# A 64-sample audio tower on one core: order of the first loads, leftovers one sample further, second logits between halves of a layer

**Profiler page.** One profiled execution on the slowest core, in us unless ns is written; L12 is line 12 of the kernel. 1 busy time (PEld: TensorE's weight loads), 2 busy tenths in 40 slices (PEclk: granted clock), 3 DMA queues, 4 the chain that ended last, 5 costly groups with the idle time before them and its releaser, 6 DMA issues. The chain is left out here.

```text
span 969.7 us, 35416 instructions
## 1 busy us (share of the span) xinstructions
PE 918.6 (95%) x12660; PEld 668.5 (69%) x12660; DVE 704.9 (73%) x1984; ACT 638.6 (66%) x1214; POOL 518.5 (53%) x815
## 2 busy tenths in 40 slices
PE   8799987999798999999999998999999999979998
PEld 3355665777576888888888884666666666658887
DVE  4677657777666677878878778888888888975553
ACT  1355666888657577877778775777777777734444
POOL 0001016888583677787878876465555556462110
PEclk7899988999999999999999999999999999989999
DMA  6715000000000000000000000000000000000001
GB/s 131 197 34 130 1 1 1 2 0 0 2 1 1 3 3 2 0 0 0 0 0 0 1 3 1 2 2 0 0 0 0 0 0 0 2 2 19 22 22 28
DMA packets 10529, 14.82 MB, mean 15 GB/s; under 512 B 8832, under 2 KB 9088, under 8 KB 9536
## 3 DMA queue, kind: packets, MB, share of 16 engines
q1 hardware_dynamic: 10336, 13.56, 5.8%
q10 hardware_dynamic: 128, 0.39, 0.1%
HBM read 11.85 MB, written 2.10 MB: 14 GB/s over the span
## 5 line engine op out<-in xcount | busy, mean ns | idle before, releaser
L1892 ACT ACTIVATE e_hid<-ps,cst 128x512 f32<-128x512 f32 x256 | 155.0, 688 | 53.1 <-PE ps L1654 53.0
L1590 POOL TENSOR_TENSOR e_acc<-e_acc,e_part 128x512 f32<-128x512 f32 x96 | 122.2, 1273 | 34.6 <-DVE e_part L1820 27.7
L1666 PEld LDWEIGHTS ps<-ew,e_hid 128*64 128x64 f32 x4096 | 124.8, 138 | 21.9 <-issue 10.4
L1666 PE MATMUL ps<-ew,e_hid 128*64 128x64 f32 x4096 | 133.8, 224 | 0.0
L1654 PE MATMUL ps<-e_xs,ew 64*128 64x256 f32 x1024 | 128.1, 389 | 0.7 <-ACT e_hid L1892 0.7
L1820 DVE TENSOR_TENSOR e_part<-ps,e_wt 128x512 f32<-128x512 f32 x128 | 86.7, 687 | 44.9 <-PE ps L1666 41.6
L1654 PEld LDWEIGHTS ps<-e_xs,ew 64*128 64x128 f32 x1024 | 93.5, 186 | 16.2 <-issue 2.6
L2097 POOL TENSOR_TENSOR a_sum<-a_part 128x256 f32<-128x256 f32 x64 | 46.7, 729 | 90.0 <-DVE a_part L2207 90.0
L2167 PEld LDWEIGHTS ps<-cst,a_ex 128*128 128x128 f32 x512 | 55.8, 141 | 50.4 <-issue 50.4
L2196 DVE TENSOR_REDUCE a_rmax<-ps 128x8 f32<-128x1024 f32 x64 | 78.1, 1220 | 16.5 <-PE ps L2159 15.3
L2199 DVE TENSOR_TENSOR a_diff<-ps,a_rmax 128x1024 f32<-128x1024 f32 x64 | 78.3, 1224 | 2.9
(11 more groups left out here) (273 smaller groups left out, 1992.4 us busy)
## 6 DMA issues: line engine op xcount, KB each, us to landing
x_in<-x_dram SPq DMA_DIRECT2D x14, 384.0 KB, 6.1
cst<-cst_dram SPq DMA_DIRECT2D x1, 3101.0 KB, 15.3
out_dram<-e_res SPq DMA_DIRECT2D x16, 128.0 KB, 2.0
ew<-ew_dram SPq DMA_DIRECT2D x1, 1024.0 KB, 8.4
ew<-ew_dram SPq DMA_DIRECT2D x1, 512.0 KB, 9.3
cst<-cst_dram SPq DMA_DIRECT2D x1, 448.0 KB, 7.6
x_in<-x_dram ACTq DMA_DIRECT2D x2, 192.0 KB, 4.7
x_in<-x_dram SPq DMA_DIRECT2D x2, 192.0 KB, 5.3
```

Of the source, the lines that this page charges most:

```text
L1590: eng.tensor_tensor(acc[:, :, :, :], acc[:, :, :, :], part[n % RING][:, :, :, :], ALU.add).then_inc(sum_sb.sem, 1)
L1666: mm = eng.matmul(m.ps[rows, 6 + n % 2, to:to + C], hid[e % 8][:, a:a + C], w2[:, e * C:e * C + C], start=True, stop=True)
L1892: nc.scalar.activation(hid[e % 8][:, :].rearrange("p (r t) -> p r t", r=2), m.ps[:, 4 - 2 * (n % 2):6 - 2 * (n % 2), j * 256:(j + 1) * 256 ...
```

**Old kernel.**

- median of three runs: 970.06 us
- the profiled execution, its time / its span: 971.51 us / 969.7 us
- TensorE matmul busy: 918.6 us, 95% of the span
- VectorE busy: 704.9 us, 73%
- ScalarE busy: 638.6 us, 66%
- GpSimd busy: 518.5 us, 53%
- DMA moved: 14.82 MB
- granted TensorE clock, mean: 0.975

**Computes.**

```python
def reference(x, ...):                    # x: 64 x 8192, f32
    h = tokenizer(x)                      # conv(2->16), relu, maxpool 8; conv(16->64), relu, maxpool 4;
                                          # self-attention over 128 positions; strided conv -> 64 x 128 x 64
    h = h + attn0(layernorm(h), ...)      # norm, 1 local and 7 linear heads, norm, gelu MLP
    h = h + ffn0(layernorm(h), ...)       # 16 experts, top 2, norm
    h = h + attn1(layernorm(h), ...)      # 8 heads, softmax, output projection
    h = h + ffn1(layernorm(h), ...)
    return h

def ffn1(x, router_w, router_b, W1, b1, W2, b2):   # 32 experts with 16 hidden columns each, top 1
    idx = jnp.argmax(x @ router_w.T + router_b, axis=-1)
    h = relu(einsum('nd,ndh->nh', x, W1[idx]) + b1[idx])
    return relu(einsum('nh,nhd->nd', h, W2[idx]) + b2[idx])
```

**Patch.** The diff moves work. At the start, the second half of the first group's input is requested after the first constants have arrived, together with the first half of the second group's, and ahead of the second convolution's weights; one of four filler products is dropped. In the tokenizer's last groups three filler products are added. In the later stages the leftovers of the norm before are run one sample or one group later, and GpSimd's wait for the second part of a norm stands behind other work of the same group. In the last experts the logits of the second group are computed between the two halves of the first layer of the group before (`between`).

```diff
@@ -142,6 +142,7 @@
 
     x_sem = [ctx.enter_context(nc.semaphore(f"x_loaded{b}")) for b in range(2)]
     x_first = ctx.enter_context(nc.semaphore("x_first_loaded"))
+    x_next = ctx.enter_context(nc.semaphore("x_next_loaded"))
     padded = ctx.enter_context(nc.semaphore("edges_zeroed"))
     std = ctx.enter_context(nc.semaphore("norm_std"))
     prep = ctx.enter_context(nc.semaphore("norm_folded"))
@@ -202,7 +203,11 @@
     def load_first(eng, r):
 
         load_half(eng, 0, 0, r, slice(0, H2 // 2), x_first)
+
+    def load_next(eng, r):
+
         load_half(eng, 0, 0, r, slice(H2 // 2, H2))
+        load_half(eng, 1, 1, r, slice(0, H2 // 2), x_next)
 
     m.load_first = lambda eng: load_first(eng, 1)
 
@@ -214,10 +219,11 @@
                 load_half(eng, g, b, r)
 
         load_first(eng, 0)
-        eng.wait_ge(x_first, 32)
+        eng.wait_ge(m.cst_sem, 16)
+        load_next(eng, 0)
         m.load_w2(eng)
         for r in range(2):
-            load_half(eng, 1, 1, r)
+            load_half(eng, 1, 1, r, slice(H2 // 2, H2))
         m.load_rest(eng)
         load(2, 0)
         load(3, 1)
@@ -255,6 +261,11 @@
             if isinstance(g, int) and g == 0:
                 if h == 0:
                     eng.wait_ge(x_first, 32)
+                elif h == 2:
+                    eng.wait_ge(x_sem[b], 32)
+            elif isinstance(g, int) and g == 1:
+                if h == 0:
+                    eng.wait_ge(x_next, 32)
                 elif h == 2:
                     eng.wait_ge(x_sem[b], 32)
             elif h == 0:
@@ -424,17 +435,20 @@
             values(NG - 1, 1)
             eng.wait_ge(m.a1_weights_sb, 2)
             m.early["a0_biases"](eng)
+            busy(eng, m, 1, 1)
             turn(NG - 2)
+            busy(eng, m, 1, 1)
             energy(NG - 1, 1)
             attend(NG - 2, 0)
             conv3(NG - 2)
             turn(NG - 1)
+            busy(eng, m, 1, 1)
             attend(NG - 1, 1)
             m.early["a0_turn"](eng)
             conv3(NG - 1)
 
         eng.wait_ge(m.warm_sem, 1)
-        for _ in range(4):
+        for _ in range(3):
             eng.matmul(m.ps[:, 7, :], m.warm[:, 0:P], m.warm[:, :], start=True, stop=True)
         eng.wait_ge(prep, 1)
         steps(eng, first, rest, tail)
@@ -530,8 +544,8 @@
             maxima(0)
             reduce1(2, 0, 1)
             reduce2(1, 0)
+            reduce1(2, 0, 2)
             reduce2(1, 1)
-            reduce1(2, 0, 2)
 
         def rest(g, b):
             reduce1(g + 1, 1 - b, 3)
@@ -566,11 +580,7 @@
             count(NG - 2)
             add(NG - 1, 1)
 
-        def last():
-            count(NG - 1)
-            m.parts["n1"][0](eng, 1)
-
-        m.left["tokenizer"] = last
+        m.left["tokenizer"] = lambda: count(NG - 1), lambda: m.parts["n1"][0](eng, 1)
         steps(eng, first, rest, tail)
 
     def act(eng):
@@ -579,6 +589,7 @@
         nc.scalar.activation(r1[:, :], col(m, "v1r"), ACT.Sqrt, bias=m.eps[:, :]).then_inc(std, 1)
         nc.scalar.activation(rr[:, :], m.cst[:, a:a + 2 * d + 1:d], ACT.Sqrt, bias=m.eps[:, :]).then_inc(std, 1)
         nc.scalar.activation(r2[:, :], col(m, "v2r"), ACT.Sqrt, bias=m.eps[:, :]).then_inc(std, 1)
+        load_next(eng, 1)
         eng.preload_act_table_set(LOGS)
 
         def relu1(g, b):
@@ -989,8 +1000,6 @@
         def rest(g, b, left, back):
             if left is None:
                 return
-            if isinstance(g, int) and g == 1:
-                eng.wait_ge(*norm_late)
             if left > 1:
                 inputs(g + 2, b)
             queries(g)
@@ -1000,6 +1009,8 @@
                 values(g + 1, 1 - b)
                 differences(g + 1, 1 - b)
             probabilities(g)
+            if isinstance(g, int) and g == 1:
+                eng.wait_ge(*norm_late)
 
         for b in range(2):
             eng.memset(v0[b][:, :, :], 0.0).then_inc(once, 1)
@@ -1259,6 +1270,9 @@
             if left is not None:
                 local_maxima(g)
                 key_sums(g)
+            if left == 2 and not back:
+                varied()
+            if left is not None:
                 query_sums(g)
             if left is None:
                 m.parts["n2"][2](eng, 0)
@@ -1277,10 +1291,11 @@
                 count(g - 2, 1)
             if back:
                 out(g - 1)
-            if left == 2 and not back:
+            if left == 2 and back and isinstance(g, int):
                 m.parts["n1"][2](eng, 1)
 
-        m.left["tokenizer"]()
+        counted, varied = m.left["tokenizer"]
+        counted()
         eng.wait_ge(pre_sb, 5)
         tokens(0, 0)
         key_maxima(0)
@@ -1356,12 +1371,13 @@
                 keys(g + 1, 1 - b)
             if left == 0:
                 m.parts["n2"][1](eng, 0)
+            if left == 2 and not back:
+                m.parts["n1"][1](eng, 1)
 
         eng.wait_ge(pre_sb, 5)
         features(0)
         inputs(1, 1)
         keys(0, 0)
-        m.parts["n1"][1](eng, 1)
         lagged(eng, TG, lambda g, b: None, rest)
 
     return dict(pool=pool, pe=pe, dve=dve, act=act)
@@ -1610,6 +1626,8 @@
                 T.scale(eng, g + 2, b)
             elif more:
                 m.early["pool"](eng, 0, 0)
+            else:
+                m.early["pool"](eng, 1, 1)
             add(g, 5)
             add(g, 6)
             add(g, 7)
@@ -1618,10 +1636,9 @@
             eng.tensor_tensor(fold[:, :, :], acc[:, :, 0, :], acc[:, :, 1, :], ALU.add).then_inc(sum_sb.sem, 1)
 
         def tail(g, b):
-            m.early["pool"](eng, 1, 1)
             scale(g - 1)
 
-        m.left["pool"] = {0: lambda: centre(TG - 1), 1: lambda: scale(TG - 1)}
+        m.left["pool"] = {1: lambda: centre(TG - 1), 2: lambda: scale(TG - 1)}
         eng.wait_ge(*T.norm)
         eng.memset(wT[:, :], 0.0).then_inc(zeros, 1)
         T.pool(eng, 0, 0)
@@ -1857,7 +1874,6 @@
         def summed():
             sums(TG - 1)
             count_y(TG - 1)
-            variance(TG - 1)
 
         def scaled():
             result(TG - 2)
@@ -1868,7 +1884,8 @@
             result(TG - 1)
             count(TG - 1)
 
-        m.left["dve"] = {0: summed, 1: scaled, 2: last, 3: lambda: m.parts["n5"][0](eng, 1)}
+        m.left["dve"] = {0: summed, 1: lambda: variance(TG - 1), 2: scaled, 3: last,
+                         ("second", 0): lambda: m.parts["n5"][0](eng, 1)}
         best(0)
         choose(0)
         soften(0)
@@ -2109,7 +2126,7 @@
             eng.memset(sums, 1.0).then_inc(ones_set, 1)
             eng.memset(v[b][:, :, H * V:], 1.0).then_inc(ones_set, 1)
         after = dict(m.left["pool"])
-        after["second", 2] = lambda: eng.wait_ge(T.norm[0], 4)
+        after["second", 3] = lambda: eng.wait_ge(T.norm[0], 4)
         after["last", 0] = lambda: m.early["e1"](eng, 0)
         after["last", 1] = lambda: m.early["e1"](eng, 1)
         rounds(eng, ("lag2", "x1"), turned, early=1, lag2=lag2, after=after)
@@ -2184,7 +2201,7 @@
                                     v[b][:, s, head * V:head * V + W], start=True, stop=True)
             mm.then_inc(sum_ps.sem, 1)
 
-        after = {("last", 1): lambda: m.early["e1_turn"](eng), ("last", 2): lambda: m.early["e1_logits"](eng),
+        after = {("last", 2): lambda: m.early["e1_turn"](eng), ("last", 3): lambda: m.early["e1_logits"](eng),
                  TS: lambda: m.early["e1_turn_hot"](eng)}
         rounds(eng, ("now", "x0", "lag1", "x1", "lag2", "x2"), turned, piece, done=1, after=after,
                now=now, lag1=lag1, lag2=lag2)
@@ -2211,7 +2228,7 @@
             eng.bn_stats(m.stat[:, sample(g, s), :], m.h[:, sample(g, s), :]).then_inc(h_stat.sem, 1)
 
         after = dict(m.left["dve"])
-        after["second", 1] = lambda: m.parts["n5"][2](eng, 1)
+        after["second", 2] = lambda: m.parts["n5"][2](eng, 1)
         after["second", 3] = lambda: m.early["e1_sel"](eng)
 
         def last():
@@ -2257,8 +2274,8 @@
             nc.scalar.activation(prob[s % 2][:, :, :], m.ps[:, 4:6, :].rearrange("p a (j t) -> p (a j) t", t=P),
                                  ACT.Identity).then_inc(prob_sb.sem, 1)
 
-        after = {"prologue": lambda: eng.preload_act_table_set(LOGS), 0: m.left["act"], "round": lambda: m.parts["n5"][1](eng, 1),
-                 ("late", 2): lambda: m.parts["n6"][1](eng, 0), ("last", 1): lambda: m.early["e1_act"](eng)}
+        after = {"prologue": lambda: eng.preload_act_table_set(LOGS), 1: m.left["act"], ("second", 0): lambda: m.parts["n5"][1](eng, 1),
+                 ("late", 2): lambda: m.parts["n6"][1](eng, 0), ("last", 2): lambda: m.early["e1_act"](eng)}
         rounds(eng, ("x0", "lag1", "x1", "now", "x2"), turned, piece, after=after, now=now, lag1=lag1)
 
     return dict(pool=pool, pe=pe, dve=dve, act=act)
@@ -2353,14 +2370,14 @@
     def pool(eng):
         def rest(g, b, left, back):
             if (left or 0) > 1:
+                T.pool(eng, g + 2, b)
                 if back and isinstance(g, int):
```

(19 more changed lines are left out.)

**Estimate beforehand.** The prediction took TensorE as the bound, idle about 51 of 969.7 us. Its terms 4 + 2 + 1.5 = 7.5 us, taken from 970.1, gave about 962.6, with some doubt 963 us, range 957 to 970.

**Outcome.** The kernel now needs 1.0% less time.

The changed kernel takes 963.0 us (median of four runs, 959.45 to 964.62); the kernel before took 971.86 us beside it (970.06 to 982.06). The ratio is 0.9897, with a 95% interval of 0.9857 to 0.9937: faster by about 1%. Ratios here are those on record, taken over the runs of both kernels; they differ a little from the quotients of the medians. The profiled execution of the changed kernel took 963.74 us, its span is 962.0 us. TensorE is busy for 914.2 us of it (918.6 before), and its mean granted clock is 0.984 (0.975 before).

The account below looks back on a forecast made before the run.

Parts of the forecast that it names:

- the 192 KB of the prediction: At the start: with 192 KB of the second group's input queued ahead of the weights, TensorE's 2.49 us wait should go.
- The term of the start: Start: input wait gone, about 5 us of half-speed stretch saved, some 2 us possible idle; counted 4 of 7 us.
- The end of the tokenizer and the first attention groups: Fillers before waits of 1.57, 1.21, 1.11 us, later leftovers at the 3.39 us query-tile wait; 2 us gain together.
- The step that failed: After the tokenizer: the 3.39 us wait for a query tile stands behind leftovers that now come later; within the 2 us.
- The fillers at the tokenizer's end: About 1 us of filler before each wait; VectorE's and ScalarE's chains don't shorten with TensorE's clock; within the 2 us.
- The last experts: Before the last experts: half the first layer fills the 1.8 us wait; norm work may give some back; counted 1.5 us.
- The half clock: Before the last experts, TensorE's 5.30 us at 0.50: perhaps 1 us gained from the clock.
- The other moved leftovers: Between the other stages: they touch waits of 2 to 3 us; counted 0.
- The rival: Late second half halves the clock 3 us earlier, leftovers hold up two stages: 974 us; chance of slower 0.08.

**Why the prediction was right, and which of its terms were not.**

The forecast was 963 us, between 957 and 970, faster by over 0.5%. Measured were 963.0 us and a ratio of 0.9897. The total was met in part by luck, because errors cancelled. The forecast was 4 us for the start, 2 for the tokenizer's end with the first attention groups, 1.5 for the last experts and 0 for the rest, 7.5 in all; the two traces show 7.56, -1.78, 0.59 and 1.36 us, 7.73 in all.

**The main cause.** The change is faster because the first half of the second group's input is requested ahead of the second convolution's weights, so that TensorE no longer waits 2.49 us for it and no longer runs the next 10 us at half clock. With the start's part of the change alone the kernel took 964.17 us against 970.8; with everything but the start it took 968.94 us; and with the start's part but for that half group it took 971.21 us against 972.31, no gain at all. Earlier constants and one filler fewer, which let the first product start 1.3 us earlier, are worth nothing by themselves: TensorE then waits 3.94 us for the second group. What is moved ahead are two requests of 192 KB, not the 192 KB of the prediction, and one of them goes over ScalarE's queue. Whether the order, the smaller requests or the second queue brings the gain was not separated.

**The term of the start: the mechanism was right, the size too small.** The prediction counted 4 of 7 us, since TensorE might idle 2 us in front of the first group's late second half and the clock might fall there. It waited 0.77 us, the clock held, and the first key and query product came at 20.84 us instead of 28.40: 7.56 us, of which 6.6 remain in the time of the kernel that has only this part. With the data as late as ever and two filler products in the wait, that product came at 23.33 us, so that about 5 us of the 7.56 are the half-speed stretch and not the wait. TensorE's granted clock between 14.1 and 25 us was 0.53 before, 1.2 GHz for nearly all of it, after an idle time of 2.49 us, and 1.00, 2.4 GHz, with the fillers as with the early data. The Trainium skill, "TensorE: Matmul & The Clock Gate", Part 1, states that a hardware monitor sets the clock to half or full by how busy the array has lately been; the fall behind 2.49 us of idle time agrees with it. That the clock then stayed low for 10 us with TensorE busy is not explained by it.

**The end of the tokenizer and the first attention groups: the sign of the sum was wrong.** The prediction counted a gain of 2 us for both together. The tokenizer's end did bring 2.07 us, but attention 0 lasted 3.85 us longer, 110.35 us against 106.50. The step that failed is that leftovers which come later would shorten the wait for the query tile and cost nothing. They shortened it, from 3.39 to 2.25 us, but one group later they stand in the way. The last part of the norm, its inverse, now stands on VectorE in front of a copy (a_ek) that TensorE needs. VectorE's timeline of the changed kernel, its first and last row of the inverse and the copy, then TensorE's rows on both sides of its wait, then a row of GpSimd from the group before:

```profile
162.01 0.33 DVE L778 TENSOR_SCALAR norm_var<-norm_var 128x16 f32<-128x16 f32 x1
...
163.29 0.17 DVE L766 SCALAR_TENSOR_TENSOR norm_rstd<-norm_m,norm_dd 128x16 f32<-128x16 f32 x1
163.58 0.42 DVE L1242 COPY a_ek<-ps 128x256 f32<-128x256 f32 x1
...
162.46 0.63 PE L1129 MATMUL ps<-cst,a_lprob 128*128 128x128 f32 x4 [0.17 <-POOL a_lprob L995]
164.06 0.34 PE L1136 MATMUL ps<-a_tok,a_ek 128*64 128x64 f32 x4 [0.97 <-DVE a_ek L1242]
...
152.77 1.04 POOL L995 TENSOR_TENSOR a_lprob<-a_lex,a_lrec 128x512 f32<-128x512 f32 x1
```

The copy follows seven small operations that take from 162.01 to 163.46 us, and TensorE waits 0.97 us for it. From the product in front of the wait (L1129) to the one behind it (L1136) it is 1.60 us; with the leftovers back in their old place it is 0.55 us, and there is no wait. Two more kernels with the new order have 1.60 us there, the kernel before has 0.56. So 1.05 us are the leftovers'.

The larger new wait, 2.05 us for GpSimd's probabilities (a_lprob), is no loss of the same kind. With the leftovers back it is 0.24 us, but the query wait in front of it is 3.40 us instead of 2.25. GpSimd begins these probabilities 11.58 us after the stage's first product, and 11.47 with the leftovers back; TensorE's product behind both waits starts at 12.77 and 12.66 us. The norm's sums, moved in front of VectorE's query sums, cost 0.1 us; the wait changed its place.

The rest is the clock, as far as the traces show it. Against the kernel before, attention 0 is 0.09 us ahead at that product (12.86 us there) and 2.11 us behind at the same product of the next group (21.27 us against 19.16). In between TensorE works through at half clock until 159.8 us, where in the kernel before the half clock was over at 164.3 us, soon after that product. Then come the 1.04 us at the copy, and 0.70 us more until the MLP, for which no cause is shown. With the leftovers back the stage lasted 108.26 us and the kernel took 958.9 us; the 1.76 us that it was still longer than before arise in the same half-speed stretch. In all, 6.8 us of the stage ran at half clock before, 10.2 us in the other two; three more kernels with the old order took 108.58, 108.82 and 106.52 us, with 13.7, 13.6 and 6.8 us at half clock. What decides where the clock falls stays open.

**The fillers at the tokenizer's end kept the clock, and it was worth little.** Without them TensorE runs at 0.51 from 128.1 to 138.4 us, and the kernel takes 963.58 us, not distinguishable from 963.0. The prediction had this right in that TensorE's clock is not what sets the pace there: 10 us at half clock cost 1.25 us. By the first product of the MLP nothing was left of them; the kernel without fillers was 0.79 us ahead there. This holds beside the moved leftovers. From the key and query product to the MLP, a kernel with neither fillers nor moved leftovers (it had the start's part alone) took 231.32 us, and the changed kernel with its first leftovers put back, which has the fillers, 228.08 us. So the fillers may be worth more without the moved leftovers; they were not taken out of that kernel.

**The last experts: the term was too large.** The prediction counted 1.5 us. The wait of 1.8 us for the last attention part went down to 0.4. But the second half of the first layer and the logits only bring TensorE sooner to its next wait, 2.0 us for the next group's normalised input, which GpSimd makes only after it has added up that same last attention part. And the 6.8 us at half clock stay. From the seventh group of attention 1 (the second attention) to the end the changed kernel is 0.59 us shorter. The half clock was counted as perhaps 1 us of gain; none is seen.

**The other moved leftovers were counted as 0.** The first six groups of attention 1 are 2.61 us shorter, where a wait of 2.41 us for VectorE's differences is gone. The four kernels with the old order there took 101.7, 100.2, 101.7 and 101.7 us for those groups, the four with the new one between 99.0 and 99.1 us, so this gain repeats. It includes clock: each of the four with the old order spent 3.4 us of those groups at half clock, none of the others did. The stage from the MLP to the first experts grew by 1.25 us, but the changed kernel spent 6.8 us of it at half clock and the kernel before 3.4, so that this cannot be put down to the leftovers. Neither part was tried alone.

**The rival** was that the first group's late second half would bring the clock down 3 us sooner, and that the leftovers would hold up two stages, for 974 us in all. Its first half did not happen: the data came 0.77 us late. Its second half did, in one stage: TensorE waited 0.97 us for a copy behind the leftovers.

**What to carry to other kernels.**

Read an early wait together with the stretch behind it: here 2.49 us of idle TensorE stood for 7.56 us, because the next 10 us ran at half clock. Here it paid to queue first what the next products need, cut into the halves in which they use it, and to put weights that are needed later behind. Before work is moved "one place later" on an engine, look at what stands behind the new place: 1.5 us of norm in front of a copy made TensorE wait 0.97 us. And judge a new wait together with the one in front of it, by the start of the product behind both: here a wait went from 0.24 to 2.05 us and that product came only 0.1 us later.

**What the runs showed of the hardware.**

Time saved from half clock is not always kept. With two fillers in the early wait the product at 23.33 us came 5.07 us sooner, but the next fall of the clock came at 34.9 us and lasted 10.2 us, where the kernel before had one of 6.8 us from 41.4; of 5.07 us, 3.3 were left in the profiled execution, and 1.9 in the medians, which the interval of the ratio (0.9944 to 1.0016) does not tell from none. At the tokenizer's end the fillers took away 10 us at half clock and shortened the stretch by 1.25 us.

An idle time of 2.49 us was followed by 10.9 us at 0.53, with TensorE busy for 10.87 us of them. In the changed kernel idle times of 0.77 and 0.19 us at the same place left the clock at 1.00. No size of gap that is safe can be read from these traces: in the changed kernel the half clock from 33.5 to 40.3 us came behind a wait of 1.42 us at 31.6 us, while one of 1.40 us at 136.7 us was followed by full clock until 153.0 us.
